# The context's turn in thirds behind the first low halves of a batch, its loads behind the fourth

### What is the reference?

```python
Q = (X @ Wq.T + bq).reshape(b, lq, h, d)
KV = (encoder_out @ Wkv.T + bkv).reshape(b, lk, h, 2 * d)
K, V = (KV[..., :d], KV[..., d:])
scores = jnp.einsum('bqhd,bkhd->bhqk', Q, K) / SCALE
weights = jax.nn.softmax(scores, axis=-1)
attn = jnp.einsum('bhqk,bkhd->bqhd', weights, V).reshape(b, lq, h * d)
out = attn @ Wo.T + bo
```

### Which lines change?

The whole context was turned by one DMA at the start of a batch, and its halves for two batches on were loaded in thirds behind the turns of tiles 1, 2 and 3. Now it is turned by three DMAs of four chunks each, behind the turns of tiles 0, 1 and 2, and the three loads follow one another behind the turn of tile 3. The counts of `c_turned1` are three times as large.

```diff
         def sync_split_in(sp, b, third):
 
             if third == 0:
-                wait_apart(sp, "sp", (sem("c_turned1"), 16 * b))
+                wait_apart(sp, "sp", (sem("c_turned1"), 48 * b))
...
-        def sync_turn_context1(sp, b, par):
-
-            wait_apart(sp, "sp", (sem("split_in1"), 48 * (b + 1)))
-            wait_apart(sp, "sp", (sem("scores1"), (b - 1) * T1))
-            sp.dma_start_transpose(c_t1[par].rearrange("p c n k -> p (c n) k"), c_split1.rearrange("p c n e -> p (c n e)"))\
-                .then_inc(sem("c_turned1"), 16)
+        def sync_turn_context1(sp, b, par, third):
+
+            if third == 0:
+                wait_apart(sp, "sp", (sem("split_in1"), 48 * (b + 1)))
+                wait_apart(sp, "sp", (sem("scores1"), (b - 1) * T1))
+            part = slice(4 * third, 4 * third + 4)
+            sp.dma_start_transpose(c_t1[par][:, part].rearrange("p c n k -> p (c n) k"),
+                                   c_split1[:, part].rearrange("p c n e -> p (c n e)")).then_inc(sem("c_turned1"), 16)
...
-            sync_turn_context1(sp, 0, 0)
+            for third in range(3):
+                sync_turn_context1(sp, 0, 0, third)
...
                 sync_keep(sp, b, par, 2)
-                if not last:
-                    sync_turn_context1(sp, b + 1, 1 - par)
                 for t in range(T1):
                     sync_turn1(sp, b, par, t)
...
-                    if 1 <= t < 4 and not (isinstance(b, int) and b + 2 >= B):
-                        sync_split_in(sp, b + 2, t - 1)
+                    if t < 3 and not last:
+                        sync_turn_context1(sp, b + 1, 1 - par, t)
+                    if t == 3 and not (isinstance(b, int) and b + 2 >= B):
+                        for third in range(3):
+                            sync_split_in(sp, b + 2, third)
                     if t >= 5 and not last:
                         sync_keep(sp, b + 1, 1 - par, t - 5)
...
         def pe_scores1(pe, b, par, t):
             if t == 0:
-                pe.wait_ge(sem("c_turned1"), 16 * (b + 1))
+                pe.wait_ge(sem("c_turned1"), 48 * (b + 1))
```

### What did one profiled run look like?

One profiled execution on the slowest core, in us unless ns is written; L12 is line 12 of the kernel. 1 busy time (PEld: TensorE's weight loads), 2 busy tenths in 40 slices (PEclk: granted clock), 3 DMA queues, 4 the chain that ended last, 5 costly groups with the idle time before them and its releaser, 6 DMA issues.

```text
span 1310.4 us, 27967 instructions
## 1 busy us (share of the span) xinstructions
PE 1144.0 (87%) x10056; PEld 654.3 (50%) x10056; DVE 892.8 (68%) x1250; ACT 698.3 (53%) x967; POOL 510.6 (39%) x344
## 2 busy tenths in 40 slices
PE   0769899999999998777879889899999989899974
PEld 0335556665665656533434455454555545455542
DVE  6456666666666673687777667677576857767668
ACT  0435455555555555445666546466465656556542
POOL 5157766666765633234022222323232322222220
PEclk9979899999999999699999999899999999999996
DMA  5144344443444353003029987989688888988530
GB/s 158 50 127 138 109 123 125 135 137 121 127 135 139 115 126 80 6 2 47 1 55 155 142 145 142 153 141 154 130 159 144 148 152 147 155 147 151 106 69 15
DMA packets 271256, 151.00 MB, mean 115 GB/s; under 512 B 233713, under 2 KB 244449, under 8 KB 271201
## 3 DMA queue, kind: packets, MB, share of 16 engines
q1 hardware_dynamic: 264944, 147.11, 54.8%
q10 hardware_dynamic: 6256, 3.16, 1.0%
HBM read 61.93 MB, written 12.80 MB: 57 GB/s over the span
## 4 chain that ended last, share of the span: by engine, by line
PE 62%; DVE 12%; issue 8%; ACT 6%; DMA 5%; SPq 3%; ACTq 3%; POOL 0%; DVEq 0%; POOLq 0%
PE bank L853 11%; PE bank L871 11%; PE bank L728 7%; PE bank L752 6%; PE bank L756 5%; PE bank L769 4%; PE bank L821 4%; DMA region<-wg_sb 3%; ACTq L385 3%; DVE neg_max L1546 2%; DMA region<-u_w 2%; DVE region L1696 2%; SPq L462 2%; DVE e_row L1507 2%; PE bank L829 2%
## 5 line engine op out<-in xcount | busy, mean ns | idle before, releaser
L1507 DVE CUSTOM_DVE_ANT_0 e_row<-bank,region 112x1500 f32<-112x1500 f32 x128 | 220.1, 1720 | 125.4 <-PE bank L728 124.0
L1201 ACT ACTIVATE region<-bank 125x896 f32<-125x896 f32 x192 | 176.0, 917 | 202.6 <-PE bank L756 202.6
L1546 DVE TENSOR_REDUCE neg_max<-bank 128x1 f32<-128x1500 f32 x112 | 192.5, 1719 | 126.5 <-PE bank L853 126.3
L853 PE MATMUL bank<-region 128*128 128x500 f16 x1008 | 234.5, 378 | 3.2 <-ACT e_row L1228 1.8
L1237 ACT COPY region<-bank 128x768 f16<-128x768 f16 x224 | 177.9, 794 | 108.0 <-PE bank L821 108.0
L1228 ACT ACTIVATE e_row<-bank,neg_shift 128x1500 f32<-128x1500 f32 x112 | 169.2, 1511 | 81.8 <-DVE neg_shift L1550 41.8
L554 POOL CAST u_w<-e_row 128x1500 f16<-128x1500 f32 x56 | 80.6, 1440 | 242.1 <-ACT e_row L1228 214.3
L554 POOL CAST wg_sb<-e_row 128x1500 f16<-128x1500 f32 x56 | 83.1, 1484 | 211.6 <-ACT e_row L1228 147.5
L853 PEld LDWEIGHTS bank<-region 128*128 (+1 forms) x1008 | 97.3, 98 | 108.3 <-issue 4.0
L752 PE MATMUL bank<-row_of,region 112*128 112x448 bf16 x384 | 137.7, 359 | 7.9 <-ACT region L1201 7.9
L871 PE MATMUL bank<-region 125*128 125x384 f16 (+1 forms) x576 | 130.8, 359 | 14.5 <-DMA region<-wg_sb 12.0
(11 more groups left out here) (218 smaller groups left out, 1524.4 us busy)
## 6 DMA issues: line engine op xcount, KB each, us to landing
region<-region SPq DMA_DIRECT2D x192, 96.0 KB, 2.2
region<-split_rows SPq DMA_DIRECT2D x72, 250.0 KB
c_in<-in_ctx SPq DMA_DIRECT2D x16, 750.0 KB
split_rows<-region SPq DMA_DIRECT2D x16, 750.0 KB
region<-in_mask_Bx1xSxS_if SPq DMA_DIRECT2D x32, 328.1 KB
g_w<-split_rows SPq DMA_DIRECT2D x24, 250.0 KB
x_norm_t<-inverse_rows SPq DMA_DIRECT2D x16, 256.0 KB, 4.6
x_norm_t<-inverse_rows SPq DMA_DIRECT2D x16, 192.0 KB, 6.6
```

Source lines behind the costliest of these rows:

```text
L853: last = pe.matmul(score_banks1(par, t)[:, k, :], q1[:, ql, b, 128 * t:128 * (t + 1)], c_t1[par][:, 4 * k:4 * k + 4, cl, 0:KP], start=(ql ...
L1201: act.activation(p0[:, 2 * i:2 * i + 2, :], ring0("s", h, i)[0:KP, :, 0:HALF_ROWS], ACT.Exp, scale=SCALE0)\
L1507: dve.tensor_tensor_reduce(out=masked.rearrange("p (a k) -> p a k", a=3), in0=bank[0:R0, 0:3, 0:4 * KP], in1=mask_bias[par][:].rearrange(" ...
L1546: dve.tensor_reduce(neg_max[:, t:t + 1], score_banks1(par, t), AX.XY, ALU.max, negate=True)\
```

### What were the times without the change?

| what | before |
|---|---|
| time, median of 3 runs | 1309.55 us (1305.81 to 1319.06) |
| the profiled execution's time, and its span | 1312.12 us, 1310.4 us |
| PE, DVE, ACT, POOL busy over the span | 87%, 68%, 53%, 39% |
| DMA traffic | 151.00 MB, mean 115 GB/s |
| PE busy from 894.2 to 932.7 us | 33.12 us of 38.50 us |
| PE busy from 932.7 to 970.3 us | 37.60 us of 37.60 us |

### What did the forecast say?

No engine was simply full; TensorE waited in some batches for transposes in SyncE's DMA queue, 86% occupied. Eight waits of 3.1 us (25 us) would go and some come back, about 20 us less: 1290 us, range 1266 to 1312.

### Faster or slower?

The kernel now needs 2.7% less time.

| what | before | changed |
|---|---|---|
| time, median | 1308.74 us (4 runs, 1305.81 to 1319.06) | 1275.32 us (4 runs, 1271.12 to 1279.43) |
| ratio to before | 1 | 0.9734, 95% interval 0.968 to 0.9788 |
| span of the profiled execution | 1310.4 us | 1272.3 us |
| PE busy; mean granted clock | 1144.0 us; 0.964 | 1134.7 us; 0.970 |
| DMA traffic | 151.00 MB | 151.00 MB |

The kernel became 2.7% faster, 33.4 us.

The account below looks back on a forecast made before the run.

Parts of the forecast that it names:

- no turn would land later than before: SyncE's queue in layer 1's attention: the fifth low half's turn has as much ahead of it as before, so none lands later.
- the first low half no longer stands behind 6.0 us of issue: Start of a batch: the context's turn, 8.3 us to land, moves from ahead of the first low half to behind it.
- VectorE's wait for the turn goes: Start of a batch: VectorE's 2.43 us wait for the first low half's turn goes, partly hidden under TensorE's wait.
- tile 3's turn lands some 3 us sooner: Fourth low half: two loads of 250 KB fewer ahead, so its 8.91 us landing shrinks by some 3 us.
- eight waits of 3.1 us: TensorE in attention: about one wait of 3.1 us in every second batch goes, 25 us in all.
- some 5 us come back: Fifth low half's turn: three loads in a row precede it in a nearly full queue, leaving about 20 us saved of 25.
- The way to the other side: SyncE's queue, not order, limits: 750 KB delays the fifth turn, VectorE waits, near 1335 us; slower by over 1% had 0.12.
- The queue's 86% occupation: SyncE's DMA queue in layer 1's attention: occupied 86% of that stretch, holding the transposes TensorE waits for.

### Why was the prediction right?

Forecast were 1290 us, 20 us less than before, a range of 1266 to 1312 us and 60% for faster by over 1%. The kernel took 1275.3 us, 33.4 us less. The direction was right, and so was the mechanism, a reordered queue that no longer makes TensorE wait. The sum was too small because it left out two terms, and one step was wrong without harm: that no turn would land later than before.

**The main cause** is the order in SyncE's one queue. The product of the weights with the context first needs the low half of tile 3 turned by a transposing DMA, and ahead of that turn stood two loads of 250 KB that nothing needs for a whole batch; and ahead of tile 0's turn stood the context's, also not needed before the next batch. With both put back behind what is needed first, and the context's turn left whole, the kernel took 1273.0 us against 1311.9 us; with only the loads put back it took 1294.1 us, and with only the context's turn put back 1366.1 us. The two parts aren't a sum (18 us saved and 54 us lost against 39 us saved): each hid the other. What the one hid of the other is seen in the landing of tile 3's turn. In the kernel before it landed after 7.3 to 9.1 us in seven batches, and TensorE waited; it landed after 5.8 to 6.4 us in six others, and TensorE did not wait. With the context's turn alone moved it took 8.7 to 10.0 us in all 13 of them, and TensorE waited in all. Why the same two loads delay it more in one batch than in the next is not shown. Its distance from the context's turn goes with it in part only: 19.4 us apart there was no wait (932.69 to 952.06 us in the trace of the kernel before) and with the context's turn alone moved, at 10.4 us, one of 4.67 us, but at 16.4 us there was one of 3.10 us in one batch and none in another (970.33 to 986.77 us).

**Point by point.**

- That the first low half no longer stands behind 6.0 us of issue: right. The context's turn was on the chain and is gone from it, and TensorE's wait at the turn of the row sums fell from 14.1 to 3.0 us. The forecast counted this part as mostly hidden; it wasn't.
- That VectorE's wait for the turn goes: only in that place. All of VectorE's waits for turns of low halves were 18.9 + 7.8 = 26.7 us in 14 waits and are 17.8 + 10.8 = 28.6 us in 25, the longest 2.2 us instead of 3.4. They moved off TensorE's path.
- That tile 3's turn lands some 3 us sooner where it had taken 8.91 us: right and more, 4.2 us in the batch looked at and 3.9 to 5.5 us in 13.
- That no turn would land later than before, since the fifth (tile 4's) has as much ahead of it: wrong. It landed after 4.2 to 6.7 us before and 7.7 to 9.8 us after, with the three loads now right ahead of it.
- That eight waits of 3.1 us, 25 us, would go, and some 5 us come back: this term was a little too large, seven waits with 19.2 us, of which 2.1 us came back at the turns of the high halves (5.3 to 7.4 us). Over two batches after, TensorE was busy 68.94 us of 69.65 us. But two terms were left out. One is the 11.1 us at the row sums. The other is the clock: after the three longest of the seven waits, 3.10 to 3.25 us, TensorE was granted 0.50 to 0.57 of its clock for the next 3 us, and after the other four, 1.3 to 2.9 us, its full clock. One of the three:

```profile
919.70:922.80 3.10, 3.04 (x13) 1.61 (x14) 1.69 (x1) 0.38 (x2) 0.00 (x0) 0.57 0.29 63
```

(window, its us, busy us of PE, PEld, DVE, ACT, POOL, granted clock, DMA share, GB/s.) Without such waits TensorE's busy time for the same work fell from 1144.0 to 1134.7 us, at a mean clock of 0.970 instead of 0.964. Together 19.2 - 2.1 + 11.1 + 9.3 = 37.5 us, of the 38.1 us between the two profiled spans.
- The context's turn in thirds got no price, and it has none: with it alone the ratio was 1.0018 (0.9993 to 1.0042).
- The way to the other side, that 750 KB in a row would delay the fifth turn, VectorE wait 2 us in each of 16 batches, and the time be 1335 us (32 us on top of 1310 are rather 1342): the delay is there, with 1.49 us of VectorE in the batch looked at, but costs nothing that can be measured. With the loads one each behind tiles 3, 4 and 5 the ratio was 0.9729 (1272.1 us), and in a row 0.9704 (1273.0 us, on another chip). The queue's 86% occupation was not a limit; it now runs at 88.7%.

### What carries over to other kernels?

Where one engine issues all DMAs on one queue, find the transfer that the next stage needs first and look at what stands ahead of it: one load of 250 KB directly ahead of the needed turn in each batch cost some 70 us here (ratio 1.0267 against 0.9729), a second load further ahead another 18 us (1.0408), while the same loads behind it cost nothing that was measured. A wait that is taken off one place can let the next one grow: moving the context's turn alone looks like half of a gain and was a loss of 54 us, so parts of such a change are to be judged together. Price a wait of TensorE with the slow clock that can follow it, not by its idle time alone: with the context's turn alone moved, the kernel had 32 us more idle time of TensorE and 22.4 us more busy time.

### What did the runs show of the hardware that had not been expected?

- How long the issue of a large transposing DMA holds SyncE's queue differs with its place. Ahead of tile 0, 1.5 to 2.2 us behind two loads of 250 KB, the context's turn took 6.0 to 7.1 us of issue and 8.3 us (median) to land. Behind tile 0, 8 to 13 us behind those loads, it took 3.8 to 4.5 us of issue and 5.8 us to land. That the loads make the difference is likely and was not tested by itself.
- Cut in three and issued in a row ahead of tile 0 it held the queue 6.27 us in all in one batch: no gain and no loss from smaller transposes.
- The issue of a low half's turn, 1.4 us elsewhere, took 4.62 us directly behind the three loads.
- A transfer of 192 KB with a load of 250 KB issued directly behind it landed after 6.5 us (median), and without such a load after 3.5 us.
- A wait of 4.67 us of TensorE was followed by 4.9 us at a granted clock of 0.50, and one of 3.10 us by 3.1 us at 0.57; waits of 1.3 to 2.9 us in the same kernel as the latter were followed by the full clock. The length alone doesn't decide: with one load ahead of tile 3's turn one wait of 3.15 us was followed by 3 us at the full clock, and one of 3.12 us by 3 us at 0.68.
